# Column sums of x by small matmuls, a snapshot ahead of a square, and a block difference on GpSimd, in an eight-core Trainium2 kernel

## The chip, the cores and the metric

The kernel runs on the eight cores of one Trainium2 chip, two dies of four cores (0 to 3 and 4 to 7). All cores run the same program on their own columns of the output. The metric is the device time of the slowest core, in microseconds (us), as the median of several runs. A core has TensorE (PE), VectorE (DVE), ScalarE (ACT), GpSimd (POOL) and SyncE (SP), each with its own queue, executed in order, and 16 DMA engines that all queues feed.

## The reference, cut to what matters

```
x: (2, 4096, 4096)                       # 8192 rows of 4096
xn = layernorm(x)                        # (x - mean) / sqrt(var + 1e-5), by row
attn = einsum('ds,td->st', w1, w2) * sparse_mask
y = gelu(einsum('bds,st->bdt', xn, attn) + b2)          # exact gelu
f = einsum('bsh,oh->bso', xn, W * block_mask)
out = x + y + f
```

Each core computes 512 of the 4096 columns of y and of f. The layernorm is taken out of the products: with r the reciprocal deviation and m the mean of a row, xn times A is r (x A) - r m (column sums of A). So the products run on raw x in bf16, and each row needs its mean and its mean square.

## The kernel before

The rows are 64 tiles of 128. A prologue (to about 250 us) builds A, the masked product of the weights, in SBUF; both right-hand matrices (A and the masked W) then stay there. Tiles 0 to 5 are computed plainly: a product Y and a product F each, of 32 matmuls of 128x128 by 128x512. The other 58 tiles go in 29 pairs, tile a (even) and tile b (odd), by a Winograd form of the two-by-two product: seven products of 16 matmuls each instead of eight. The two tiles of a pair are the two halves of the left matrix, each tile's 4096 columns being two blocks of 2048 (`a[0]`, `a[1]`, `b[0]`, `b[1]`). The left-hand sums are

```
S1 = b0 + b1      S2 = S1 - a0      S4 = a1 - S2      S3 = a0 - b0 (written over b0)
```

and the right-hand combinations T1 to T4 are made once. Results C11, C12 (tile a) and C21, C22 (tile b) are sums of products that accumulate in three PSUM banks. Where a bank is needed in two results, ScalarE copies it on the way (a snapshot, scaled by r) to one of three buffers, and GpSimd adds the snapshot to the slot of that result. The bank itself goes on accumulating. The last step of a result is VectorE's final (L734), bank times r plus slot.

Order of the work for pair p, each engine's queue written out by hand:

- TensorE: P1 (after its fourth matmul the group product), P4 of the pair before, P6, P5, P7, P3, P2. P6 waits for the snapshot of C11, P7 for that of C12 and for S3, P3 for that of C22.
- VectorE: final C11 of p-1, the group chain, sum_1 of p+1 (L679), the sum of the columns of S1 by row (L668), final C21 of p-1, the sum of squares of tile b of p+1 (L653), sum_2 (L688), sum_4 (L696), sum_3 (L703), the sum of S4 (L668), the sum of squares of tile a (L653), finals C22 and C12 of p.
- ScalarE: Gelu C11 of p-1, two preparations (minus r m times the column sums, L858), snapshot C11, the square of tile b of p+1 (L827, fp32 out to a buffer that both tiles of a pair use in turn), two preparations, Gelu C21 of p-1, snapshot C12, half the square of tile a (L835), snapshot C22, the other half (L837), Gelu C22, Gelu C12. The square of a tile needs VectorE to have summed the one before.
- GpSimd: the root of the group, the Gelu sum of C11 (L1034), preparation sums of C22, C12, C11 (L1015), snapshot sum of C11 (L1025), preparation sum and Gelu sum of C21, snapshot sums of C12 and C22, the load of tile b of p+2 (L982, 1 MB in fp32, cast to bf16 on the way), Gelu sum C22, the load of tile a of p+2, Gelu sum C12.
- SyncE: the stores of the results and the loads of bias and residual into the six slots (L1145, L1146), one after the other; a slot is loaded again when its store has landed.

The group product (L423, L429) adds over the columns of the array what VectorE has summed by row: k = 0, 1 of `S4v` are the sums of squares of the tiles, k = 2, 3 the sums of S4 and S1. As S1 + S4 = a0 + a1 and S1 = b0 + b1, a second round of matmuls adds S1's sum to S4's. VectorE's group chain (L715 to L724) makes r and r m of it, and GpSimd the root in its middle. A load of x into a block waits until the last product that reads the block is done: that of tile b for P7, that of tile a for P2. The tiles 0 to 5 have their column sums from TensorE: eight matmuls with 32 columns of weights at four places of the array (`x_sums`, L377), and VectorE sums the bank (L660).

## Time and profile before

| what | value |
|---|---|
| time, median of three runs | 1198.17 us (1194.52 to 1204.35) |
| the profiled execution | 1200.08 us, its slowest core (2) spans 1198.5 us |
| spans of the eight cores | 1168.0 to 1198.5 us |
| busy share, TensorE | 88% |
| busy share, VectorE | 68% |
| busy share, GpSimd | 47% |
| busy share, ScalarE | 35% |

The profile is that of the slowest core. Busy shares are over the whole span, and in the first 250 us VectorE and ScalarE have little to do. A row of a timeline is: start in us, length in us, engine, line, operation, what it writes and reads, how many in a row, and in brackets how long the engine stood idle before it and what ended that. A matmul's length includes its way through the array, so one after another they start closer together than their length.

### The profile page before, as it was taken

How to read it: one execution, taken by the hardware profiler on the slowest of the kernel's cores; microseconds unless marked ns; L12 is line 12 of the kernel's file. 1: busy time of each engine (PE TensorE's matmuls, PEld its weight loads, DVE VectorE, ACT ScalarE, POOL GpSimd, SP SyncE). 2: the span in 40 equal slices, each digit the busy share in tenths (PEclk: the TensorE clock that was granted, in tenths of full speed). 3: DMA queues.
4: the chain of work that ended last, by engine and by line, in shares of the span. 5: the costliest groups of instructions: out<-in, count | busy, mean ns of one | idle time of the engine just before them, and what ended most of it. 6: DMA issues, size and time to landing. Idle time of an engine off the chain costs nothing.

```text
span 1198.5 us, 16103 instructions; the slowest of 8 cores (1168.0 to 1198.5 us)
## 1 busy us (share of the span) xinstructions
PE 1060.7 (88%) x5228; PEld 521.1 (43%) x5228; DVE 821.0 (68%) x591; ACT 417.2 (35%) x434; POOL 566.6 (47%) x534
## 2 busy tenths in 40 slices
PE   3769999999894899999889999989999999988897
PEld 1324444444342344444444444444444444444443
DVE  0003112226577988898989889888989899998881
ACT  0000000004242455544444444445554544444441
POOL 2111111132324566565666655656656666556653
PEclk9899999999997999999999999999999999999999
DMA  7999999999966466665666566666666655666641
GB/s 104 195 172 202 186 188 183 190 180 220 243 119 144 103 137 140 142 124 123 137 128 128 127 137 142 134 128 141 140 140 136 133 124 128 136 129 137 135 101 41
DMA packets 84034, 173.02 MB, mean 144 GB/s; under 512 B 8560, under 2 KB 56176, under 8 KB 81264
## 3 DMA queue, kind: packets, MB, share of 16 engines
q0 software_dynamic: 27408, 113.26, 55.4%
q1 hardware_dynamic: 56544, 58.74, 16.1%
q8 instruction: 43, 0.70, 0.2%
q14 instruction: 39, 0.32, 0.1%
HBM read 262.14 MB, written 16.78 MB: 233 GB/s over the span
## 4 chain that ended last, share of the span: by engine, by line
PE 43%; DMA 21%; DVE 11%; issue 11%; POOL 6%; ACT 5%; SPq 0%; ACTq 0%; DVEq 0%; POOLq 0%
PE ps L447 30%; PE ps L534 10%; DMA M<-w_in 9%; DMA M<-x_in 5%; DVE S L653 4%; DMA AW<-W_in 4%; DVE tr L734 3%; ACT M L827 2%; DMA out_t<-tr 2%; DMA tr<-xres_in 2%; POOL tr L1025 2%; ACT sn L869 1%; ACT pr L858 1%; POOL stt L990 1%; PE ps L519 1%
## 5 line engine op out<-in xcount | busy, mean ns | idle before, releaser
L447 PE MATMUL ps<-AW,M 128*128 128x512 bf16 x1856 | 420.0, 383 | 13.2 <-ACT sn L869 11.5
L447 PE MATMUL ps<-TT,M 128*128 128x512 bf16 x1392 | 310.9, 380 | 21.9 <-ACT sn L869 20.3
L653 DVE TENSOR_REDUCE S<-M 128x128 f32<-128x4096 f32 x64 | 282.3, 4410 | 26.3 <-ACT M L827 26.3
L447 PEld LDWEIGHTS ps<-AW,M 128*128 128x128 bf16 x1856 | 206.4, 114 | 209.8 <-issue 32.1
L1015 POOL TENSOR_TENSOR tr<-tr,pr 128x512 f32<-128x512 f32 x128 | 193.8, 1526 | 184.9 <-DMA tr<-xres_in 129.4
L447 PEld LDWEIGHTS ps<-TT,M 128*128 128x128 bf16 x1392 | 155.8, 113 | 172.2 <-issue 35.8
L827 ACT ACTIVATE M<-M 128x4096 f32<-128x4096 bf16 x36 | 130.2, 3616 | 272.5 <-PE ps L534 251.4
L534 PE MATMUL ps<-M 128*128 128x512 bf16 x832 | 183.0, 383 | 6.8 <-DMA M<-w_in 6.8
L1034 POOL TENSOR_TENSOR tr<-tr 128x256 f32<-128x256 f32 x116 | 110.9, 957 | 145.0 <-ACT tr L875 144.4
L589 DVE TENSOR_TENSOR AW<-ps,tr 128x512 bf16<-128x512 f32 x32 | 20.0, 684 | 207.6 <-PE ps L534 204.6
L875 ACT ACTIVATE tr<-tr 128x256 f32<-128x256 f32 (+1 forms) x122 | 51.8, 425 | 273.9 <-DVE tr L734 273.9
L1025 POOL TENSOR_TENSOR tr<-tr,sn 128x512 f32<-128x512 f32 x87 | 135.9, 1575 | 5.3 <-ACT sn L869 1.1
L668 DVE TENSOR_REDUCE S<-M 128x128 f32<-128x2048 bf16 x58 | 132.2, 2279 | 3.0
L534 PEld LDWEIGHTS ps<-M 128*128 128x128 bf16 x832 | 81.6, 99 | 108.3 <-issue 13.0
L858 ACT ACTIVATE pr<-cs,stt 128x512 f32<-128x512 f32 x128 | 85.6, 713 | 123.3 <-DVE stt L724 114.6
L950 POOL DMA_DIRECT2D M<-w_in x62 | 33.0, 535 | 189.6 <-PE ps L534 138.9
L734 DVE SCALAR_TENSOR_TENSOR tr<-ps,stt,tr 128x512 f32<-128x512 f32 x128 | 90.1, 738 | 31.0 <-PE ps L447 18.0
L835 ACT ACTIVATE M<-M 128x2048 f32<-128x2048 bf16 x28 | 53.6, 1916 | 76.2 <-DVE S L653 76.2
L519 PE MATMUL ps<-M 128*128 128x512 bf16 x192 | 49.2, 419 | 30.5 <-PEq L200 16.6
L696 DVE TENSOR_TENSOR M<-M 128x2048 bf16<-128x2048 bf16 x29 | 60.3, 2079 | 3.0
L869 ACT ACTIVATE sn<-ps,stt 128x512 f32<-128x512 f32 x87 | 58.3, 670 | 4.2 <-PE ps L447 4.2
L423 PE MATMUL ps<-S,oned 128*32 128x128 f32 x256 | 14.0, 288 | 51.0 <-DVE S L653 51.0
(63 smaller groups left out, 594.8 us busy)
## 6 DMA issues: line engine op xcount, KB each, us to landing
M<-x_in POOLq DMA_DIRECT2D x63, 1024.0 KB, 10.3
M<-w_in POOLq DMA_DIRECT2D x72, 512.0 KB, 22.5
tr<-b_in SPq DMA_DIRECT2D x116, 128.0 KB, 2.3
tr<-xres_in SPq DMA_DIRECT2D x116, 128.0 KB, 2.4
out_t<-tr SPq DMA_DIRECT2D x116, 128.0 KB, 2.3
tr<-sm_in SPq DMA_DIRECT2D x16, 512.0 KB, 13.2
TT<-fm_in POOLq DMA_DIRECT2D x8, 512.0 KB, 41.4
AW<-W_in POOLq DMA_DIRECT2D x8, 512.0 KB, 50.5
```

Source lines behind the costliest of these rows:

```text
L447: m = t.matmul(out[:, :], bchunk(blk, c), rhs(b_name, c), start=(first and c == 0), stop=(last and c == HC - 1), skip_group_check=True)
L519: i = t.matmul(ps[b * 4 + j][:, :], w1s[:, n % 8, dd, j * 128:(j + 1) * 128], w2T32[:, d, :], start=(d == 0), stop=False)
L534: i = t.matmul(ps[(b % 2) * 4 + j][:, :], w1s[:, n % 8, dd, j * 128:(j + 1) * 128], w2T32[:, d, :], start=(d == 0), stop=(d == SC - 1))
L653: v.tensor_reduce(S4v[:, i // 2 % 2, i % 2, :], xsq.rearrange("p (h k l) -> p k h l", h=8, l=4), AX.XY, ALU.add).then_inc(s_sum, 1)
L668: v.tensor_reduce(S4v[:, group_of(p) % 2, k, :], block(place[name, p][0]).rearrange("p (h k l) -> p k h l", h=4, l=4), AX.XY, ALU.add).the ...
L734: v.scalar_tensor_tensor(slot(u), bank(u)[:, :], rstd(unit_tile(u)), slot(u), ALU.mult, ALU.add).then_inc(fin, 1)
L827: s.activation(square_out(i), x_whole(i), AF.Square).then_inc(x_sq, 1)
L858: s.activation(dst, src, AF.Identity, scale=nmr(unit_tile(u))).then_inc(prep, 1)
L869: s.activation(snap_buf(n), src[:, :], AF.Identity, scale=rstd(unit_tile(u))).then_inc(snap, 1)
L1015: g_.tensor_tensor(slot(u), slot(u), prep_buf(n), ALU.add).then_inc(pre_op, 1)
L1025: g_.tensor_tensor(slot(u), slot(u), snap_buf(n), ALU.add).then_inc(sn_op, 1)
L1034: g_.tensor_tensor(slot_right(u), slot_right(u), slot_left(u), ALU.add).then_inc(out_op, 1)
```

## The change

Four things. The sums over the columns of S1 and S4 are made by TensorE as for the plain tiles: four matmuls each with 32 columns of weights (`pair_sums`), S1's starting bank 6 and S4's adding to it, so that the bank holds the sum for tile b after the first and the sum for tile a after the second; VectorE sums the bank over its columns each time. The group product needs no second round. S3 goes from VectorE to GpSimd in four pieces of 512 columns, two before and two after the load of tile b (around the snapshot sum of C22). ScalarE takes the snapshot of C22 ahead of the square of tile a, which is whole again. And VectorE's order changes: sum_2 follows sum_1, and the sums of the two banks stand later.

```diff
             def group_product(g):
...
                 last = {0: ("q0", "x1", "q1"), 1: ("x3", "q3"), 2: ("q5", "x5")}.get(
-                    g, (f"q{tile_a(g - 3)}", ))
+                    g, (f"q{tile_a(g - 3)}", ("S4", g - 3)))
...
-                if g >= 3:
-                    for j in range(4):
...
+            def pair_sums(p, name):
+                if name == "S1":
+                    t.wait_ge(s_op, 3 * p + 1)
+                    if p == 0:
+                        t.wait_ge(fin, fin_no["F", 2])
+                    else:
+                        t.wait_ge(s_sum, sum_no["S4", p - 1])
+                else:
+                    t.wait_ge(s_op, 3 * p + 3)
+                    t.wait_ge(s_sum, sum_no["S1", p])
+                for h in range(4):
+                    at = 32 * h
+                    m = t.matmul(ps[6][at:at + 32, :], oneb[:, 0:32],
+                                 block(place[name, p][0])[:, h * 512:(h + 1) * 512],
+                                 start=(name == "S1"), stop=(name == "S4"),
+                                 tile_position=(0, at), skip_group_check=True)
+                m.then_inc(xp_mm, 1)
...
                 run(C, place["S1", p][0], "T1", True, False)
+                if p + 1 < NP:
+                    pair_sums(p + 1, "S1")
...
-                t.wait_ge(s3_op, p + 1)
+                t.wait_ge(s3_op, 4 * p + 4)
...
                 run(C, place["S4", p][0], "B22", False, True)
+                if p + 1 < NP:
+                    pair_sums(p + 1, "S4")
...
             y_product(5)
+            pair_sums(0, "S1")
             f_product(5)
+            pair_sums(0, "S4")
...
             def pair_x_stat(p, name):
                 k = {"S1": 3, "S4": 2}[name]
-                v.wait_ge(s_op, 3 * p + (1 if name == "S1" else 3))
+                v.wait_ge(xp_mm, 2 * p + (1 if name == "S1" else 2))
                 counted((name, p))
                 v.tensor_reduce(S4v[:, group_of(p) % 2, k, :],
-                                block(place[name, p][0]).rearrange(
-                                    "p (h k l) -> p k h l", h=4, l=4),
-                                AX.XY, ALU.add).then_inc(s_sum, 1)
+                                ps[6].ap().rearrange("p (k l) -> p k l", l=4),
+                                AX.X, ALU.add).then_inc(s_sum, 1)
...
             square_stat(5)
-            sum_1(0)
-            pair_x_stat(0, "S1")
             final(("F", 2))
             final(("F", 3))
+            sum_1(0)
             group_chain(2)
             square_stat(tile_b(0))
             sum_2(0)
             sum_4(0)
-            sum_3(0)
-            pair_x_stat(0, "S4")
             final(("Y", 4))
             final(("F", 4))
+            pair_x_stat(0, "S1")
             square_stat(tile_a(0))
             final(("Y", 5))
+            pair_x_stat(0, "S4")
...
                 if p + 1 < NP:
                     sum_1(p + 1)
-                    pair_x_stat(p + 1, "S1")
+                    sum_2(p + 1)
                 if p > 0:
                     final(("C21", p - 1))
                 if p + 1 < NP:
                     square_stat(tile_b(p + 1))
-                    sum_2(p + 1)
                     sum_4(p + 1)
-                    sum_3(p + 1)
-                    pair_x_stat(p + 1, "S4")
+                    pair_x_stat(p + 1, "S1")
                     square_stat(tile_a(p + 1))
                 final(("C22", p))
                 final(("C12", p))
+                if p + 1 < NP:
+                    pair_x_stat(p + 1, "S4")
...
                 snapshot(("C12", p))
+                snapshot(("C22", p))
                 if p + 1 < NP:
-                    square_halves(tile_a(p + 1), lambda: snapshot(("C22", p)))
-                else:
-                    snapshot(("C22", p))
+                    square(tile_a(p + 1))
...
+            def sum_3(p, k):
+                if k == 0:
+                    g_.wait_ge(s_op, 3 * p + 1)
+                    g_.wait_ge(x_ld[tile_a(p) % 8], x_count(tile_a(p)))
+                    g_.wait_ge(x_sq, square_no[tile_b(p)])
+                a, b = block(place["a", p][0]), block(place["b", p][0])
+                at = slice(512 * k, 512 * (k + 1))
+                g_.tensor_tensor(b[:, at], a[:, at], b[:, at], ALU.subtract).then_inc(s3_op, 1)
...
             add_prep(("F", 5))
+            for k in range(4):
+                sum_3(0, k)
             x_load(tile_b(1))
             add_gelu(("F", 4))
             x_load(tile_a(1))
...
                 add_snap(("C12", p))
+                if p + 1 < NP:
+                    sum_3(p + 1, 0)
+                    sum_3(p + 1, 1)
                 add_snap(("C22", p))
                 if p + 2 < NP:
                     x_load(tile_b(p + 2))
+                if p + 1 < NP:
+                    sum_3(p + 1, 2)
+                    sum_3(p + 1, 3)
                 add_gelu(("C22", p))
```

All other waits for S3 count four steps a pair instead of one.

## Rows read from the trace of the kernel before

**Rows 1.** The spans and clocks, median of each die's cores.

```profile
die 0 (median of its cores): 1195.0 us, clock 0.979
die 1 (median of its cores): 1177.1 us, clock 0.980
```

**Rows 2.** Groups by line on TensorE: count | busy us, mean ns | idle before.

```profile
L447 PE MATMUL ps<-TT,M 128*128 128x512 bf16 x1392 | 310.9, 380 | 21.9 <-ACT sn L869 20.3
...
L423 PE MATMUL ps<-S,oned 128*32 128x128 f32 x256 | 14.0, 288 | 51.0 <-DVE S L653 51.0
```

**Rows 3.** L423, group products from 388 us on: first and last start.

```profile
L423 PE MATMUL ps<-S,oned x224: 269/273/397, 415.2 to 1162.3; 128*32 128x128 f32 x112
```

**Rows 4.** Timeline of TensorE in the prologue, around one set of column sums.

```profile
276.61 0.61 PE L377 MATMUL ps<-M,oneb 128*32 128x512 bf16 x8
277.16 7.10 PE L353 MATMUL ps<-AW,M 128*128 128x512 bf16 x32
```

**Rows 5.** Timeline of VectorE in one pair, 885 to 913 us.

```profile
885.48 2.05 DVE L734 SCALAR_TENSOR_TENSOR tr<-ps,stt,tr 128x512 f32<-128x512 f32 x3
...
890.65 1.23 DVE L679 TENSOR_TENSOR M<-M 128x2048 bf16<-128x2048 bf16 x1
...
896.34 4.42 DVE L653 TENSOR_REDUCE S<-M 128x128 f32<-128x4096 f32 x1 [1.41 <-ACT M L827]
```

**Rows 6.** Timeline of GpSimd in the same pair.

```profile
887.56 0.74 POOL L982 DMA_DIRECT2D M<-x_in  x1
888.32 0.74 POOL L1034 TENSOR_TENSOR tr<-tr 128x256 f32<-128x256 f32 x1
...
898.89 1.28 POOL L1015 TENSOR_TENSOR tr<-tr,pr 128x512 f32<-128x512 f32 x1 [4.64 <-DMA tr<-xres_in]
...
901.87 1.93 POOL L1015 TENSOR_TENSOR tr<-tr,pr 128x512 f32<-128x512 f32 x1 [0.28 <-DMA tr<-xres_in]
903.76 1.72 POOL L1034 TENSOR_TENSOR tr<-tr 128x256 f32<-128x256 f32 x1
905.44 3.49 POOL L1025 TENSOR_TENSOR tr<-tr,sn 128x512 f32<-128x512 f32 x2
908.86 0.76 POOL L982 DMA_DIRECT2D M<-x_in  x1
```

**Rows 7.** Time to landing of the x loads issued at 887.56, then 915.1.

```profile
DMA to landing us min/median/max: 10.8/10.8/10.8
...
DMA to landing us min/median/max: 10.6/10.6/10.6
```

**Rows 8.** Time to landing of residual loads issued at 890.8, then 899.5.

```profile
DMA to landing us min/median/max: 8.0/8.0/8.0
...
DMA to landing us min/median/max: 2.2/2.2/2.2
```

**Rows 9.** Groups by line and shape: VectorE, ScalarE, GpSimd.

```profile
L668 DVE TENSOR_REDUCE S<-M 128x128 f32<-128x2048 bf16 x58 | 132.2, 2279 | 3.0
L827 ACT ACTIVATE M<-M 128x4096 f32<-128x4096 bf16 x36 | 130.2, 3616 | 272.5 <-PE ps L534 251.4 <-DVE S L653 15.3 <-DMA M<-x_in 5.8
L703 DVE TENSOR_TENSOR M<-M 128x2048 bf16<-128x2048 bf16 x29 | 56.2, 1937 | 0.0
L1008 POOL TENSOR_TENSOR AW<-AW,TT 128x512 bf16<-128x512 bf16 x8 | 9.0, 1146 | 4.4 <-DMA AW<-W_in 4.4
L660 DVE TENSOR_REDUCE S<-ps 128x128 f32<-128x512 f32 x6 | 4.1, 685 | 5.6 <-PE ps L377 5.6
```

**Rows 10.** Timeline of GpSimd, two snapshot sums beside VectorE's L668.

```profile
1156.04 2.50 POOL L1025 TENSOR_TENSOR tr<-tr,sn 128x512 f32<-128x512 f32 x2
```

**Rows 11.** Timelines of VectorE and GpSimd at the start of the pair loop.

```profile
364.41 0.75 DVE L734 SCALAR_TENSOR_TENSOR tr<-ps,stt,tr 128x512 f32<-128x512 f32 x1 [5.54 <-POOL tr L1015]
...
397.87 4.41 DVE L653 TENSOR_REDUCE S<-M 128x128 f32<-128x4096 f32 x1
...
377.32 0.76 POOL L982 DMA_DIRECT2D M<-x_in  x1
```

More of the change, by code:

```diff
@@ L160, in build_program @@
         xs_mm = sem("xs_mm")
+        xp_mm = sem("xp_mm")
         small_mm = sem("small_mm")
@@ L241, in build_program @@
         sum_list = ["q0", "x0", "x1", "q1", "x2", "x3", "q2", "q3", "q4", "x4", "x5", "q5"]
-        sum_list += [("S1", 0), "q7", ("S4", 0), "q6"]
+        sum_list += ["q7", ("S1", 0), "q6", ("S4", 0)]
         for p in range(1, NP):
-            sum_list += [("S1", p), f"q{tile_b(p)}", ("S4", p), f"q{tile_a(p)}"]
+            sum_list += [f"q{tile_b(p)}", ("S1", p), f"q{tile_a(p)}", ("S4", p)]
         sum_no = {n: k + 1 for k, n in enumerate(sum_list)}
@@ L423, in group_product @@
                     m = t.matmul(ps[7][at:at + 32, 0:128], oned[:, 0:32],
-                                 S4v[:, g % 2, :, at:at + 32], start=True, stop=(g < 3),
+                                 S4v[:, g % 2, :, at:at + 32], start=True, stop=True,
                                  tile_position=(0, at))
-                if g >= 3:
-                    for j in range(4):
-                        at = 32 * j
-                        m = t.matmul(ps[7][at:at + 32, 64:96], oned[:, 0:32],
-                                     S4v[:, g % 2, 3, at:at + 32], start=False, stop=True,
-                                     tile_position=(0, at))
-                m.then_inc(small_mm, 1)
+                m.then_inc(small_mm, 1)
+            def pair_sums(p, name):
[15 more added lines that the diff above has]
+                m.then_inc(xp_mm, 1)
             def rhs(name, c):
@@ L676, in sum_1 @@
                 if after["S1", p][1] >= 0:
-                    v.wait_ge(s3_op, after["S1", p][1] + 1)
+                    v.wait_ge(s3_op, 4 * after["S1", p][1] + 4)
                 b0, b1 = place["b", p]
@@ L685, in sum_2 @@
                 if after["S2", p][1] >= 0:
-                    v.wait_ge(s3_op, after["S2", p][1] + 1)
+                    v.wait_ge(s3_op, 4 * after["S2", p][1] + 4)
                 v.wait_ge(s_op, 3 * p + 1)
@@ L693, in sum_4 @@
                 if after["S4", p][1] >= 0:
-                    v.wait_ge(s3_op, after["S4", p][1] + 1)
+                    v.wait_ge(s3_op, 4 * after["S4", p][1] + 4)
                 v.wait_ge(s_op, 3 * p + 2)
@@ L697, in sum_4 @@
                                 block(place["S2", p][0]), ALU.subtract).then_inc(s_op, 1)
-            def sum_3(p):
-                v.wait_ge(x_sq, square_no[tile_b(p)])
-                v.wait_ge(s_op, 3 * p + 1)
-                a, b = block(place["a", p][0]), block(place["b", p][0])
-                v.tensor_tensor(b, a, b, ALU.subtract).then_inc(s3_op, 1)
             def step(i):
@@ L830, in square_out @@
                 return xsq if i < NSTD else xsq.rearrange("p (b n) -> p b n", b=2)
-            def square_halves(i, between):
-                square_free(i)
-                b0, b1 = place[x_name(i)]
-                s.activation(xsq[:, 0:BL], block(b0), AF.Square)
-                between()
-                s.activation(xsq[:, BL:2 * BL], block(b1), AF.Square).then_inc(x_sq, 1)
             def prepare(u):
@@ L972, in x_load @@
                         g_.wait_ge(st_set, group_of(owner) + 1)
-                        g_.wait_ge(s3_op, owner + 1)
+                        g_.wait_ge(s3_op, 4 * owner + 4)
                     else:
```

## The prediction

> **What bounds the kernel now.** I read the clocks of the cores first, then the waits of TensorE, the groups by line, one pair of tiles in the order of time on each engine, and last how long the transfers take to land. The two dies differ by 18 us at the same granted clock, so the slow cores are not slow for their clock [rows 1]. TensorE waits in two places of the pair loop: at the group product for a row sum of VectorE (L653), and after it for ScalarE's snapshot [rows 2]. From 415.2 to 1162.3 us there are 28 group products (eight of these matmuls each, one product a pair), so a pair takes 747.1/27 = 27.67 us [rows 3]. TensorE's own work is less: 112 matmuls at 7.10/32 = 0.222 us make 24.9 us [rows 4], and a group product adds 14.0/32 = 0.44 [rows 2].
>
> So the question is what else takes 27.67. VectorE is the first candidate. After the last sum of squares its three final operations stand back to back (885.48), which shows that they were late, and it waits only 1.41 us in the middle, for ScalarE's square [rows 5]. The second candidate is a ring that goes through the transfers, and it is just as long. I follow it on GpSimd [rows 6]. The a tile's load is issued at 887.56 and lands 10.8 us later, at 898.36 [rows 6, 7]. A residual load of 128 KB issued at 890.8, while that tile is on its way, lands only after 8.0 us, at 898.8; the next one, issued when the tile is in, takes 2.2 [rows 8]. GpSimd's preparation of C11 starts at 898.89, straight behind it. Then come the snapshot, the preparation of C21, a Gelu sum and two snapshot sums, and at 908.86 the next b tile's load [rows 6]. Its a tile, issued at 915.1, lands 10.6 later, at 925.7 [rows 7]. Landing to b load is 10.5 us, b load to the next a landing 16.8: together 27.3, a whole pair. That both rings are full is the key to this change: VectorE can be relieved without the pair getting shorter.
>
> **The change part by part, for one pair.**
>
> VectorE. Two sums over bf16 blocks (L668, 2.28 each) become two sums of a PSUM bank of 512 columns; those of L660 are the same operation, 0.685 each. S3 (L703, 1.94) leaves the engine [rows 9]. Together 2 x 2.28 + 1.94 - 2 x 0.685 = 5.1 us less. If VectorE alone set the pair, it would fall to TensorE's 26.0 (below) and 28 pairs would give back 28 x 1.67 = 47 us.
>
> TensorE. Eight matmuls with 32 columns of weights are added. The same set of eight in the prologue takes 276.61 to 277.16, 0.55 us, instead of 8 x 0.222, so four go side by side [rows 4]. A set of four costs 0.3 to 0.5, and there are two; the group product loses its second round, 0.1 to 0.2. Net 0.4 to 0.9, I take 0.7, which makes TensorE's work 24.9 + 0.4 + 0.7 = 26.0, still 1.7 below the pair; it falls into the wait at the group product. Between the matmuls of full width the set leaves no gap that counts. The Trainium skill (TensorEngine Tiling, Key Properties) states that changing the tiling mode drains the TensorE, which speaks against two changes of mode more in each pair; the 0.55 already holds one way in and one out, so the rule adds nothing to the sum. Both new sets also wait: that of S1 for sum_1 and that of S4 for the sum of S1's bank. Behind the second stands P2 in TensorE's queue. By the order below, S1's sum is done 9.2 us after the a landing and P3 ends later, so it costs nothing; if S1's sum came 1 us late, P2 would be 1 us late and the wait at the group product would swallow it.
>
> ScalarE. The snapshot of C22 stands ahead of the square, which becomes one instruction of 3.62 [rows 9] instead of two halves round it. It waits for P5, which is over before the square can start: the square must have VectorE's sum over the b tile. At nothing, then. If that sum were early, the square would be held for P5.
>
> The order on VectorE is what counts. sum_2 needs the a tile. Before, it came after the b tile's sum of squares (896.34 + 4.42), 2.4 us after the landing at 898.36, so the landing was covered. Now it follows sum_1 (890.65 + 1.23) [rows 5] and VectorE stands until the landing, with the final of C21, both sums of squares and all the rest behind it. Who waits for those: ScalarE's Gelu of C21, behind which the snapshot of C12 is queued, on which P7 waits. From the landing on: sum_2 1.3, the final 0.7, sum of squares b 4.4, ScalarE's square of the a tile 3.6 with 0.2 for the hand-over (sum_4 and S1's bank, 2.8, lie under it), sum of squares a 4.4, and then from the final of C22 to the a load 2.1, as from 885.48 to 887.56 [rows 5, 6], and 10.7 to the landing. That is **27.4 us**: a new ring, with 5.1 us of relief inside it already counted.
>
> GpSimd. Four pieces of 512 columns are added; L1008 is such an operation and takes 1.15 [rows 9], alone. 4.6 us a pair is well under what this engine has free, but two of the pieces are ahead of the b load. So the ring of the transfers changes like this. It loses what VectorE's two-input operations cost GpSimd now: 1.93 against 1.28 for the preparation, 1.72 against 0.74 for the Gelu sum, and 3.49 against 2.50 for two snapshot sums, the 2.50 being from the one pair in which they don't meet [rows 6, 10]; 2.6 in all. It gains 2.3 for two pieces, and something for sum_2 and sum_4, which still meet this stretch: nothing at best, 2.2 at worst (both as dear as those they replace). I take 1.1, since sum_4 begins 6.4 us after the landing and meets the pieces, and sum_2 meets only the first preparation. Landing to b load becomes 10.5 - 2.6 + 2.3 + 1.1 = 11.3. For b load to a landing I take 16.6: the a load follows some 5 us behind the b load and not 6.2, but both tiles share the transfer engines, so little is won. Sum **27.9 us**, against 27.67 now. Its bounds are 10.2 + 15.9 = 26.1 (no meeting at all, and the a load takes its 10.8 behind a closer b load) and 12.4 + 17.0 = 29.4 (all meetings, and a 16.8 that varies by a little).
>
> On this ring the Trainium skill would have it otherwise (DMA: Bandwidth & Descriptors, Queues, rings and completion order): the transfer engines take turns between the queues a packet at a time. By that a small load beside a big one would land soon, the GpSimd stretch would start before the landing, and only the VectorE ring would be left. The trace does not agree: 8.0 us beside the tile, 2.2 without it [rows 8].
>
> The start of the loop. sum_1 of pair 0 goes from a place where VectorE then idled 5.54 us for GpSimd to one behind it, 1.3 lost, while 5.1 are saved further on [rows 11]. Between them TensorE's set for S1 and the last F product wait for sum_1; that F product has room, as nothing needs it before VectorE is through. The first group product comes about 1 us sooner. But the b load of pair 1 (377.32) now stands behind four pieces, 5.5 us with meetings, so its a tile lands at about 399.5 instead of 394.6, and sum_2 waits for it: the sum of squares b starts near 401.6 instead of 397.87 [rows 11]. With 5.1 less behind it and 1.5 more for the whole square, the second group product is some 1 us later than its 415.2. Net +1. The tail has no new work.
>
> **The sum.** The pair loop costs 28 x (27.9 - 27.67) = +6, the start +1. The profiled execution took 1200.1 with a span of 1198.5; it becomes 1207, and as it lay 1.9 above the median of the runs, I predict **1205 us**.
>
> **The rivals.**
>
> Faster: the transfers give more than I grant. What speaks for it: on die 1 the same program is 18 us quicker at the same clock [rows 1], and the two rings hang on landings. If the a load lands in 9.5 instead of 10.7 and the b load to a landing takes 15.7, the rings are 26.2 and 27.0, and the slowest core gets 28 x 0.67 = 19 us back less the start's 1: 1180. With half the meetings gone too it is 26.45 a pair and 1165; between them 1176. The skill's rule on taking turns would end here too. Against it: the landing times are of the core that sets the time, and nothing is taken off the transfers. Decides from 27.25 a pair on. Chance 0.25.
>
> Slower: GpSimd's stretch before the b load grows. Two-input work on both engines at once makes each slower; the pieces of S3 meet sum_4, and those after the b load can meet the next finals' Gelu sum, ahead of the a load. If sum_4 and the pieces cost what the three do now (2.2) and b load to landing stays 16.8, the ring is 12.4 + 16.8 = 29.2, and 28 x 1.53 = 43 us more, with the start 1242; at half of it 1221. Decides from 28.1 on. Against it: sums with one input (L668, L653) don't slow GpSimd, as the 2.50 shows [rows 10], and those fill most of VectorE's time now. Chance 0.33.
>
> That the change doesn't do what it says, VectorE being relieved but TensorE bound, would be seen in no wait at the group product and a pair of 26.0: 1152. It needs the a tile to land before VectorE reaches sum_2, some 5 us earlier; no row gives that. Chance under 0.02, inside the first rival's.
>
> **How the numbers follow.** Within 1%, which is about what a measurement of this kernel can tell from no change, 0.42, my forecast. Faster by more 0.25, slower by more 0.33. The range takes in most of the first rival (down to 1172) and more than half of the second (up to 1230), which leaves out 0.1 on either side.
>
> **What would show it.** VectorE's idle time ahead of L688 (sum_2's line, before it none) should be 4 to 6 us a pair and end at a landing of x; that is the step on which all rests. TensorE's wait at the group product stays, 1.5 to 2 us a pair, now released by a sum of a PSUM bank. GpSimd is busy about 21 us a pair. The landing of the a tile to the b load is 11 to 12 us. If VectorE does not wait for x at L688, or the b load comes 10 us or less after the landing, I am wrong towards faster; if pieces of S3 take 1.7 or more each, towards slower.

## The result and the profile after

Over 21 runs of each kernel, taken side by side, the changed kernel takes 1.0097 times as long as the kernel before, with a 95% interval of [1.0067, 1.0128]. On the median of 1198.2 us that is 1209.8 us, 11.6 us slower, against the 1205 that was forecast: inside its range, and at the upper edge of "within 1%"; the interval reaches beyond that edge. (The plain median of the 21 runs is 1216.8 us, because it holds executions that one die disturbed; the ratio leaves them out.)

The two profiled executions are closer together than that: 1199.5 us after, at the low end of its runs (1199.0 to 1266.9), against 1200.1 before, which lay in the upper half of its own (1188.1 to 1205.4). So the traces show where the time is, and the size of the loss comes from the comparison. The profiled pair of executions doesn't show the loss.

The first view is again that of the clocks, the median core of each die.

```profile
die 0 (median of its cores): 1193.4 us, clock 0.982
die 1 (median of its cores): 1189.0 us, clock 0.984
```

The clock is the same or a little higher. The die that was quick at 1177.1 [rows 1] takes 12 us more, the other has kept its time. Next the groups by line and shape: count | busy us, mean ns | idle time before them and what ended it. L707 is sum_2, L698 sum_1, L688 the sums of a PSUM bank, L442 the new column sums, L1048 the pieces of S3, L1029 the snapshot sums.

```profile
L707 DVE TENSOR_TENSOR M<-M 128x2048 bf16<-128x2048 bf16 x29 | 36.4, 1256 | 113.3 <-DMA M<-x_in 105.0 <-PE ps L461 8.4
L698 DVE TENSOR_TENSOR M<-M 128x2048 bf16<-128x2048 bf16 x29 | 50.4, 1737 | 58.6 <-DMA M<-x_in 56.9 <-PE ps L461 1.7
L688 DVE TENSOR_REDUCE S<-ps 128x128 f32<-128x512 f32 x58 | 39.4, 679 | 0.0
...
L442 PE MATMUL ps<-M,oneb 128*32 128x512 bf16 x232 | 23.2, 389 | 8.5 <-DVE S L688 5.7 <-DVE M L698 2.8
...
L1048 POOL TENSOR_TENSOR M<-M 128x512 bf16<-128x512 bf16 x116 | 153.5, 1345 | 0.6
L1029 POOL TENSOR_TENSOR tr<-tr,sn 128x512 f32<-128x512 f32 x87 | 112.8, 1296 | 6.4 <-ACT sn L874 2.2
```

VectorE is relieved as meant: 655.9 us busy instead of 821.0. But it now waits 105.0 us in all for the a tile at sum_2, 3.6 a pair, and 56.9 us for the b tile at sum_1, 2.0 a pair. S3, which was 56.2 us on VectorE [rows 9], takes 153.5 on GpSimd, and this engine is busy 669.5 us instead of 566.6. The group products of TensorE (L424, one product of eight matmuls a pair) say what a pair costs.

```profile
L424 PE MATMUL ps<-S,oned x224: 269/273/298, 413.1 to 1162.0; 128*32 128x128 f32 x112
```

That is 748.9/27 = 27.74 us a pair, where it was 27.67 [rows 3]. TensorE's waits in the loop have only changed their releaser: us in total, times, longest.

```profile
PE ps L424 <- DVE S L688: 33.8, 24, 2.9
...
PE ps L461 <- ACT sn L874: 23.7, 22, 4.7
```

The wait at the group product was 51.0 us for the sum of squares [rows 2]; it is 33.8 for the bank sum. Now one pair on VectorE, in order of time; it stands beside the pair of [rows 5].

```profile
891.68 1.89 DVE L698 TENSOR_TENSOR M<-M 128x2048 bf16<-128x2048 bf16 x1 [1.54 <-DMA M<-x_in]
897.04 1.23 DVE L707 TENSOR_TENSOR M<-M 128x2048 bf16<-128x2048 bf16 x1 [3.47 <-DMA M<-x_in]
898.19 0.74 DVE L747 SCALAR_TENSOR_TENSOR tr<-ps,stt,tr 128x512 f32<-128x512 f32 x1
898.85 4.41 DVE L673 TENSOR_REDUCE S<-M 128x128 f32<-128x4096 f32 x1
903.17 2.22 DVE L715 TENSOR_TENSOR M<-M 128x2048 bf16<-128x2048 bf16 x1
...
907.08 4.42 DVE L673 TENSOR_REDUCE S<-M 128x128 f32<-128x4096 f32 x1 [1.08 <-ACT M L839]
911.41 1.40 DVE L747 SCALAR_TENSOR_TENSOR tr<-ps,stt,tr 128x512 f32<-128x512 f32 x2
```

And the same pair on GpSimd, to be laid beside [rows 6].

```profile
886.77 0.74 POOL L986 DMA_DIRECT2D M<-x_in  x1 [0.20 <-issue]
...
897.48 1.93 POOL L1019 TENSOR_TENSOR tr<-tr,pr 128x512 f32<-128x512 f32 x1 [2.77 <-DMA tr<-xres_in]
...
904.27 3.26 POOL L1048 TENSOR_TENSOR M<-M 128x512 bf16<-128x512 bf16 x2
907.49 1.28 POOL L1029 TENSOR_TENSOR tr<-tr,sn 128x512 f32<-128x512 f32 x1
908.70 0.76 POOL L986 DMA_DIRECT2D M<-x_in  x1
909.49 2.27 POOL L1048 TENSOR_TENSOR M<-M 128x512 bf16<-128x512 bf16 x2
912.81 0.72 POOL L1038 TENSOR_TENSOR tr<-tr 128x256 f32<-128x256 f32 x1 [1.05 <-ACT tr L880]
913.48 0.74 POOL L986 DMA_DIRECT2D M<-x_in  x1
```

The a loads of this pair and the next, issued at 886.77 and 913.48, land after these times.

```profile
DMA to landing us min/median/max: 10.0/10.0/10.0
...
DMA to landing us min/median/max: 12.3/12.3/12.3
```

The a tile lands at 896.8. VectorE's sum_2 starts at 897.04, and the final of C21 and both sums of squares stand in line behind it, up to the a load at 913.48: 16.7 us. GpSimd's stretch starts at 897.48 and ends with the b load at 908.70: 11.9 us after the landing. Two pieces of S3 beside sum_4 take 3.26, the next two, beside a sum of squares, 2.27. The last view is the chain that ended last, followed back over this pair and the one before: start, length, what.

```profile
859.03 10.75 DMA M<-x_in
...
870.08 0.06 DVE M L707
...
872.39 0.68 ACT sn L874
...
873.31 7.07 PE ps L461 x32
...
885.85 0.61 DVE S L688
...
886.60 0.43 PE ps L424 x8
...
912.25 0.43 ACT tr L880
...
913.48 12.32 DMA M<-x_in
```

It runs from a landing at 869.78 through sum_2, the final and Gelu of C21, the snapshot of C12, TensorE's products and the bank sum to the group product (16.8 us), then through a pair of TensorE's own work (24.8), a final and a Gelu to the a load (2.1), and 12.3 us to the landing at 925.80. That is 56.0 us for two pairs, 28.0 for each. TensorE is in the ring, though it stands still for only 2 us a pair. This is not the way that the forecast took. That one went through VectorE alone, over both sums of squares. In this pair the two ways end together: the last of TensorE's products is done at 911.37, and VectorE's second sum of squares at about the same time, before its final at 911.41. The view follows one of them and can't tell which would be the longer if the other were shortened.

### The profile page after: what moved, and what is told of

Its sections match the earlier page's. It is cut to its first block, busy times and chain, and to the rows that moved or that the text cites. A ratio compares the mean times of both kernels' runs of the same rounds, so it can differ in the third digit from the quotient of the medians.

```text
span 1197.9 us, 16307 instructions; the slowest of 8 cores (1184.2 to 1197.9 us)
## 1 busy us (share of the span) xinstructions
PE 1080.2 (90%) x5228; PEld 520.9 (43%) x5228; DVE 655.9 (55%) x562; ACT 420.1 (35%) x406; POOL 669.5 (56%) x650
## 4 chain that ended last, share of the span: by engine, by line
PE 50%; DMA 28%; issue 8%; POOL 6%; DVE 4%; ACT 2%; DVEq 0%; SPq 0%; POOLq 0%; ACTq 0%
PE ps L461 33%; DMA M<-x_in 15%; PE ps L552 14%; DMA M<-w_in 5%; DMA AW<-W_in 4%; DVE tr L747 3%; DMA out_t<-tr 2%; DMA tr<-xres_in 2%; POOL M L1048 1%; ACT sn L874 1%; POOL tr L1029 1%; PE ps L584 1%; PE ps L442 1%; POOL tr L1038 1%; ACT tr L880 1%
## 5 line engine op out<-in xcount | busy, mean ns | idle before, releaser
L461 PE MATMUL ps<-AW,M 128*128 128x512 bf16 x1856 | 424.8, 385 | 19.1 <-ACT sn L874 19.1
L839 ACT ACTIVATE M<-M 128x4096 f32<-128x4096 bf16 x64 | 232.0, 3626 | 356.6 <-DMA M<-x_in 266.2
L461 PE MATMUL ps<-TT,M 128*128 128x512 bf16 x1392 | 307.4, 381 | 4.7 <-ACT sn L874 4.7
L1019 POOL TENSOR_TENSOR tr<-tr,pr 128x512 f32<-128x512 f32 x128 | 191.4, 1507 | 183.7 <-DMA tr<-xres_in 143.7
L1048 POOL TENSOR_TENSOR M<-M 128x512 bf16<-128x512 bf16 x116 | 153.5, 1345 | 0.6
L1029 POOL TENSOR_TENSOR tr<-tr,sn 128x512 f32<-128x512 f32 x87 | 112.8, 1296 | 6.4 <-ACT sn L874 2.2
L1038 POOL TENSOR_TENSOR tr<-tr 128x256 f32<-128x256 f32 x116 | 88.5, 763 | 44.9 <-ACT tr L880 44.3
L747 DVE SCALAR_TENSOR_TENSOR tr<-ps,stt,tr 128x512 f32<-128x512 f32 x128 | 92.7, 743 | 33.6 <-PE ps L461 21.5
L707 DVE TENSOR_TENSOR M<-M 128x2048 bf16<-128x2048 bf16 x29 | 36.4, 1256 | 113.3 <-DMA M<-x_in 105.0
L698 DVE TENSOR_TENSOR M<-M 128x2048 bf16<-128x2048 bf16 x29 | 50.4, 1737 | 58.6 <-DMA M<-x_in 56.9
L537 PE MATMUL ps<-M 128*128 128x512 bf16 x192 | 48.8, 416 | 30.5 <-PEq L201 16.7
L715 DVE TENSOR_TENSOR M<-M 128x2048 bf16<-128x2048 bf16 x29 | 52.5, 1811 | 0.1
```

The source lines that it names most:

```text
L461: m = t.matmul(out[:, :], bchunk(blk, c), rhs(b_name, c), start=(first and c == 0), stop=(last and c == HC - 1), skip_group_check=True)
L747: v.scalar_tensor_tensor(slot(u), bank(u)[:, :], rstd(unit_tile(u)), slot(u), ALU.mult, ALU.add).then_inc(fin, 1)
L839: s.activation(square_out(i), x_whole(i), AF.Square).then_inc(x_sq, 1)
L1019: g_.tensor_tensor(slot(u), slot(u), prep_buf(n), ALU.add).then_inc(pre_op, 1)
L1029: g_.tensor_tensor(slot(u), slot(u), snap_buf(n), ALU.add).then_inc(sn_op, 1)
L1038: g_.tensor_tensor(slot_right(u), slot_right(u), slot_left(u), ALU.add).then_inc(out_op, 1)
```

## The experiments

All ratios are to the kernel before, with their 95% intervals. A pair is (last minus first group product)/27 of the slowest core, read from the same view as above. Diffs are against the changed kernel where nothing else is said.

| kernel | first, last group product | pair us | median us | ratio |
|---|---|---|---|---|
| before | 415.2, 1162.3 | 27.67 | | 1 |
| changed | 413.1, 1162.0 | 27.74 | 1216.8 | 1.0097 [1.0067, 1.0128] |
| 1 sum_2 back | 412.2, 1150.2 | 27.33 | 1187.7 | 0.9889 [0.9850, 0.9928] |
| 2 S3 behind the b load | 415.0, 1140.1 | 26.86 | 1177.7 | 0.9812 [0.9770, 0.9854] |
| 3 both | 410.6, 1143.0 | 27.13 | 1174.6 | 0.9794 [0.9744, 0.9843] |
| 4 before, sum_2 ahead | 414.7, 1182.0 | 28.42 | 1219.3 | 1.0157 [1.0114, 1.0199] |
| 5 column sums alone | 410.3, 1131.4 | 26.71 | 1169.2 | 0.9776 [0.9738, 0.9814] |
| 6 before, S3 on GpSimd | 409.0, 1153.9 | 27.59 | 1190.6 | 0.9969 [0.9942, 0.9996] |
| 7 both, a load first | 407.6, 1154.5 | 27.66 | 1193.6 | 0.9986 [0.9965, 1.0007] |
| 8 as 7, two pieces after the root | 408.5, 1130.8 | 26.75 | 1166.8 | 0.9743 [0.9692, 0.9794] |
| 9 as 8, Gelu sum first | 408.6, 1117.4 | 26.25 | 1153.7 | 0.9597 [0.9566, 0.9629] |
| 10 half of each a load | 415.0, 1109.1 | 25.71 | 1146.8 | 0.9531 [0.9479, 0.9583] |
| 11 square in halves | 414.6, 1193.4 | 28.84 | 1234.8 | 1.0284 [1.0236, 1.0331] |

**Runs 1 to 3: which ring.** The theory has two rings with the landing of a in them, VectorE's through sum_2 and GpSimd's through the pieces ahead of the b load. Each edit opens one.

```diff
                     sum_1(p + 1)
-                    sum_2(p + 1)
                 if p > 0:
                     final(("C21", p - 1))
                 if p + 1 < NP:
                     square_stat(tile_b(p + 1))
+                    sum_2(p + 1)
                     sum_4(p + 1)
```

> The changed kernel with VectorE's sum_2 back behind the sum of squares of tile b, the rest unchanged. My theory (two rings through the transfers, both about 27.5 to 27.9 us a pair): this opens only the ring in which sum_2 stands waiting for the a tile. The other one, landing of the a tile, GpSimd's sums with two pieces of S3, b load, next landing, stays and now has both sum_2 and sum_4 beside GpSimd's work: 11.9 to 12.4 plus 15.5, so 27.0 to 27.9 a pair and 1185 to 1208 us. Rival (sum_2's place alone takes the gain away): with the landing covered the pair falls to TensorE's own work of 26.0, about 1150 to 1160 us.

It took 0.9889, near the lower end of what was expected (1187.7 us of 1185 to 1208). The wait has left sum_2 and part of it has come back at sum_1, as the view of waits of this kernel shows.

```profile
DVE M L698 <- DMA M<-x_in: 83.2, 26, 4.4
...
PE ps L424 <- DVE S L688: 36.0, 22, 4.1
```

So the place of sum_2 costs 1.0097/0.9889 = 2.1%, more than the whole loss, and with it gone the pair still takes 27.3. On core 7 the a load now follows the b load by 3.5 to 3.7 us in every pair, with the last two pieces and a Gelu sum between them: it waits for GpSimd's own queue. Second, the pieces:

```diff
                 add_snap(("C12", p))
-                if p + 1 < NP:
-                    sum_3(p + 1, 0)
-                    sum_3(p + 1, 1)
                 add_snap(("C22", p))
                 ...
                     x_load(tile_b(p + 2))
                 if p + 1 < NP:
+                    sum_3(p + 1, 0)
+                    sum_3(p + 1, 1)
                     sum_3(p + 1, 2)
                     sum_3(p + 1, 3)
```

> The changed kernel with all four pieces of S3 on GpSimd behind the load of tile b instead of two ahead of it. My theory: landing of the a tile to b load falls from 11.9 to about 9.5 us, but VectorE still waits at sum_2 for the a tile, and that ring is 27.4 with an a load of 10.7 us: 26.9 to 27.4 a pair, 1180 to 1200 us, VectorE's wait at sum_2 still 4 us or more a pair. Rival (GpSimd's stretch before the b load is the bound, not sum_2): the pair falls by the whole 2.3 us, 1140 to 1155 us.

It took 0.9812, a little better than expected. The b load now comes 9.6 us after the landing, as a mean of the 26 pairs on core 7, and all four pieces run at 1.155 us each, away from sum_4. The stretch from the landing to the a load is the same as in the changed kernel, 16.9; what has become shorter is the a load's landing, 10.0 as a mean instead of 10.9, with 7.3 us instead of 4.9 between the two loads. Both edits together:

> Both edits together: sum_2 behind the sum of squares of tile b, and the four pieces of S3 behind the b load. My theory: both rings are open, 9.7 plus 15.5 to 16 makes 25.2 to 25.7, and TensorE's own 26.0 or a little more is what is left: 26.0 to 26.6 a pair, 1150 to 1170 us, and TensorE's wait at the group product under 0.6 us a pair. Rival (the transfer engines themselves are the bound): the pair stays over 27 us, 1185 us or more.

This missed, 1174.6 us instead of 1150 to 1170. It took 0.9794, no better than run 2 alone within the intervals, and 27.1 a pair. TensorE hardly waits for the bank sum any more (7.3 us in all), so VectorE's ring is open; what holds the pair is seen on GpSimd (core 0, beginning just after a landing).

```profile
827.66 1.27 POOL L1019 TENSOR_TENSOR tr<-tr,pr 128x512 f32<-128x512 f32 x1 [4.23 <-DMA tr<-xres_in]
...
836.87 0.76 POOL L986 DMA_DIRECT2D M<-x_in  x1
837.65 4.49 POOL L1048 TENSOR_TENSOR M<-M 128x512 bf16<-128x512 bf16 x4
842.11 0.72 POOL L1038 TENSOR_TENSOR tr<-tr 128x256 f32<-128x256 f32 x1
842.78 0.74 POOL L986 DMA_DIRECT2D M<-x_in  x1
```

From the b load to the a load it does not stand still: the a load is late because the engine is busy, not because VectorE's final is. That is a third ring, from the landing through the whole of GpSimd's stretch to the a load (15.1 from 827.66) and the load's landing; as means of this core the two are 15.7 and 11.2. I had not written it down.

**Runs 4 to 6: the three parts one by one.** Run 4 takes the kernel before and moves sum_2 ahead, nothing else.

```diff
                     pair_x_stat(p + 1, "S1")
+                    sum_2(p + 1)
                 if p > 0:
                     final(("C21", p - 1))
                 if p + 1 < NP:
                     square_stat(tile_b(p + 1))
-                    sum_2(p + 1)
```

> The kernel before with one thing changed: VectorE's sum_2 stands ahead of the final of C21 and of the sum of squares of tile b, as in the changed kernel; column sums, S3 and the snapshot as before. My theory: VectorE waits for the a tile with everything behind it, and the 5.1 us of relief are missing, so the ring is sum_2 1.3, final 0.7, squares 4.4, sum_4 2.1, S3 1.9, sum of S4 2.3, squares 4.4, to the a load 2.1, landing 10 to 10.7: 29.2 to 29.9 a pair, 1238 to 1260 us. Rival (the place of sum_2 costs nothing, VectorE's work only moves): 1190 to 1202 us.

The direction is right, the size is not: 1.0157 where 1238 us, 1.03 at least, was expected. The wait is there (90.6 us in all at sum_2, ended by x landing), and a pair takes 28.4 instead of 29.2 or more. On core 4 the landing took 10.0 us, as granted; the stretch from it to the next a load took 18.4, where the terms of the sum make 19.2. Run 5 is the reverse: the changed kernel with S3 back on VectorE as one instruction behind sum_4, and sum_2 behind the b tile's sum of squares. What remains of the change are the column sums on TensorE and the snapshot ahead of the square.

> The kernel before with the column sums on TensorE (and the snapshot ahead of the square) alone: S3 stays one operation on VectorE and sum_2 stands where it stood. GpSimd is as before. My theory: VectorE is relieved by 3.2 us and GpSimd has nothing ahead of either load, so landing to b load is 10.5 and b load to landing 15.5 to 16.3: 26.0 to 26.8 a pair, 1158 to 1175 us. Rival (VectorE's work was not the matter, the transfers set the pair at 27.3 in any case): within 1% of the kernel before, 1184 to 1208.

It took 0.9776, 1169.2 us, inside what was expected. Run 6 is the kernel before with S3 on GpSimd in the places of the change, and nothing else of it; the pieces replace this:

```diff
                     sum_4(p + 1)
-                    sum_3(p + 1)
                     pair_x_stat(p + 1, "S4")
```

> The kernel before with S3 on GpSimd in four pieces alone, two ahead of and two behind the b load; column sums, snapshot and the place of sum_2 as before, VectorE relieved by 1.9 us. My theory (after the first runs: GpSimd's whole stretch from the landing of the a tile to the next a load is on a ring): landing to b load 12.3 to 13, then the b load, two pieces and a Gelu sum make 16.5 to a load, plus 10.3 to 11 to land: 27.0 to 27.8 a pair, 1188 to 1210 us, no gain. Rival (VectorE alone is the bound): 1.5 us a pair less, 1150 to 1165 us.

0.9969: under half a per cent, as expected. The steps one behind another: from run 5 (0.9776), S3 on GpSimd gives run 1 (0.9889), 1.2% slower, and sum_2 ahead gives the changed kernel (1.0097), 2.1% slower. The column sums on TensorE, with the snapshot's new place, earn 2.2%; the two other parts lose 3.3%.

**Runs 7 to 9: an order that keeps the relief.** To shorten the third ring, run 7 takes run 3 and issues the a load ahead of the Gelu sum of C22.

```diff
-                add_gelu(("C22", p))
                 if p + 2 < NP:
                     x_load(tile_a(p + 2))
+                add_gelu(("C22", p))
                 add_gelu(("C12", p))
```

> e3_both with the load of the a tile ahead of GpSimd's Gelu sum of C22. In e3_both the stretch from landing to a load has no idle time left, 15.6 us. My theory: it gets shorter by that sum, 0.7 us, and the pair with it: 26.2 to 26.5, 1152 to 1167 us. Rival (the transfers are full, 11.4 us for an a load because both overlap more): the a load starts earlier and lands when it did, 1170 to 1178 us.

It missed by 2% and more: 0.9986. Now the store of C22, which follows its Gelu sum, is issued behind the big load instead of ahead of it. Three views of core 0: the sync queue (the store L1143 and the next residual load L1166), and the time to landing of the a load issued at 766.27 and of the store at 767.68; below them GpSimd.

```profile
767.68 0.34 SPq L1143 DMA_DIRECT2D out_t<-tr  x1
...
779.50 0.43 SPq L1166 DMA_DIRECT2D tr<-xres_in  x1
```

```profile
DMA to landing us min/median/max: 12.6/12.6/12.6
...
DMA to landing us min/median/max: 11.4/11.4/11.4
```

```profile
782.12 1.91 POOL L1019 TENSOR_TENSOR tr<-tr,pr 128x512 f32<-128x512 f32 x1 [5.77 <-DMA tr<-xres_in]
```

The store lands at 779.1, just behind the a tile (778.9); only then does the queue issue the residual load, and GpSimd's stretch starts 3.2 us after the landing instead of at it. Run 8 keeps the a load first, and moves the last two pieces of each pair, which stood behind the b load, into the next iteration, behind the root and the Gelu sum of C11, where GpSimd waits for residual loads anyway.

```diff
                     add_gelu(("C11", p - 1))
+                    sum_3(p, 2)
+                    sum_3(p, 3)
```

> e7 with the last two pieces of S3 moved into the next pair, behind the root and the Gelu sum of C11, where GpSimd waits for the residual load. Landing to a load is then 12.8 to 13.5 us of GpSimd's work, and what is left is the release of the block by P2. My theory: 26.0 to 26.4 a pair, TensorE's own work, 1148 to 1160 us. Rival (transfers full): no further gain on e7; or sum_1, which waits for the pieces, holds VectorE up: 1165 us or more.

It took 0.9743, 1166.8 us, with the store still behind the big load. That is 2.4% better than run 7 and still outside the 1148 to 1160 that were expected; of the rivals written down, the time is the one at which sum_1 holds VectorE up (1165 or more). Whether it does, this run was not asked. Run 9 puts the Gelu sum of C22 back ahead of the a load and keeps the rest of run 8.

> e8 with GpSimd's Gelu sum of C22 ahead of the a load again, so that the store of C22 is issued before the a tile fills the transfer engines. What e7 showed: with the a load first the store lands some 11 us later and the residual load of C11 behind it holds GpSimd up for 5.8. My theory: the a load is 0.7 later than in e8 but the small transfers are through earlier: 25.9 to 26.3 a pair, 1143 to 1158 us. Rival (the order of store and a load does not matter, e7 lost by something else): the same as e8 or 0.2 to 0.7 us a pair worse, 1166 to 1180 us.

It took 0.9597, as expected: 4.0% faster than the kernel before and 5.0% faster than the changed one (0.9597/1.0097 = 0.950), the best order found here. On core 0 TensorE works through the pair shown without a wait, one group product to the next 25.55 us apart, and here the a load waits for TensorE to free its place and no longer for VectorE's or GpSimd's queue.

```profile
805.63 0.43 PE L424 MATMUL ps<-S,oned 128*32 128x128 f32 x8
...
831.18 0.43 PE L424 MATMUL ps<-S,oned 128*32 128x128 f32 x8
```

```profile
805.51 0.74 POOL L986 DMA_DIRECT2D M<-x_in  x1 [0.92 <-PE ps L461]
```

**Run 10: is the landing in the ring?** The changed kernel, in which the a load brings half a tile. It leaves out the other half: half of tile a's columns keep what the block held before, so the results are not those of the reference, and only the time is of use.

```diff
+                elif i > tile_b(1) and (i - NSTD) % 2 == 0:
+                    b0 = place[x_name(i)][0]
+                    g_.dma_start(out=block(b0), in_=x_in[i, :, 0:2048]).then_inc(x_ld[i % 8], 16)
```

> The changed kernel, but from pair 2 on the load of tile a brings only its first block (512 KB); the second block keeps what it held, so half of tile a's columns are not those of the tile. Instructions on the engines are the same. It lands in about 6 us instead of 10.7. My theory (the landing of the a tile is a link of the ring at which sum_2 waits): the pair falls by all that TensorE leaves, from 27.9 to 26.0 to 26.3, 1146 to 1160 us. Rival (an order between the engines sets the pair and the transfer only fills a wait): 1190 us or more.

0.9531, at the lower end of what was expected. Every engine does the work of the changed kernel in its order, only the transfer is smaller, and 25.7 a pair is within 0.2 of TensorE's own time (run 9). So nearly the whole of what the changed kernel takes above that hangs on the transfers. It is mostly the a tile's landing, but not purely: with 512 KB less in each pair the b tile and the small transfers have the engines more to themselves too, and this run can't part the two. The half loads landed after 6.9 to 9.7 us, 7.8 as the median, not the 6 I had written.

**Run 11: the snapshot's place.** The changed kernel with the square of the a tile in two halves round the snapshot of C22, as before.

```diff
-                snapshot(("C22", p))
                 if p + 1 < NP:
-                    square(tile_a(p + 1))
+                    square_halves(tile_a(p + 1), lambda: snapshot(("C22", p)))
```

> The changed kernel with ScalarE's square of tile a in two halves round the snapshot of C22 again. My theory: nothing rests on it, since the snapshot's P7 is still running when the square starts and ScalarE is 0.2 us longer; but the snapshot now waits for VectorE's sum over the b tile, 6.4 us after the a landing, plus half a square, 8.4, while P3 wants it 7.0 after the landing: P3 1.5 us late at most, half of it swallowed by the wait at the group product. Within 0.7% of the changed kernel with a lean to slower, 1203 to 1222 us. Rival (the order helps as little as it costs): exactly the changed kernel's time, 1204 to 1210; second rival (P3 is on the ring): 1 us a pair and more, 1230 us or above.

It missed: 1.0284, a pair of 28.8 instead of 27.7, and 1234.8 us, which is what the second rival gave (P3 is on the ring). Core 6 shows why; first ScalarE, then TensorE.

```profile
887.49 1.91 ACT L847 ACTIVATE M<-M 128x2048 f32<-128x2048 bf16 x1 [3.33 <-DVE S L673]
889.31 0.67 ACT L881 ACTIVATE sn<-ps,stt 128x512 f32<-128x512 f32 x1
```

```profile
890.23 3.62 PE L461 MATMUL ps<-AW,M 128*128 128x512 bf16 x16 [1.81 <-ACT sn L881]
```

The half square waits for VectorE's sum over the b tile, which itself stands behind sum_2 and the landing; the snapshot behind it comes at 889.31, and the product that needs it, P3, starts 1.81 us late. TensorE's waits for snapshots in this kernel are 73.7 us in all, where the changed kernel has 23.7. About one us a pair is what the new place of the snapshot is worth once sum_2 stands ahead. A part of it can be the clock: from 780 to 1130 us the granted clock of core 6 is 0.98 here, and 1.00 on core 1 of the changed kernel, which on TensorE's 25 us a pair would be at most half a us. No run parts the two.

## Why the prediction was right or wrong

**The place of the loss: right.** Relief of VectorE does not shorten the pair, and the larger part of that is sum_2, which uncovers a landing. VectorE's wait there was to be 4 to 6 us a pair; it is 3.6 as a mean over all pairs and 4.0 over the 26 with a wait, at the low end, since 2.0 more a pair are spent at sum_1 on the b tile, a wait I had not priced. Run 1 gives the price of the place, 2.1%; run 4 shows the same step alone on the kernel before, 1.6%. The pieces of S3 ahead of and behind the b load are the rest (run 5 against run 1, 1.2%).

**VectorE's ring: the stretch right, the landing a little short.** I had 16.7 us from the landing to the next a load, and the pair above has 16.7 (896.8 to 913.48); over core 1 it is 16.9 as a mean and never under 16.7. The same least stretch, 16.7, stands on all eight cores, which is the best sign that this ring holds the pair. For the landing I had taken 10.7, and it is 10.9 as a mean of the core, from 9.4 to 12.5. Together that is 27.7 (16.86 and 10.88), against the 27.4 of the sum. The b load is now 4.9 us ahead of the a load as a mean, where it was 6.1 before, and the two overlap for longer. That this lengthens the landing fits run 2 (7.3 us ahead, landing 10.0) and run 1 (3.6 ahead, 11.2) but not run 3 (5.9 ahead, 11.2), so it is not shown.

**The ring of the transfers: not as hard a ring as I made it.** Landing to b load is 11.9 us as a mean (11.3 predicted), b load to the next a landing 15.8 (16.6). That these two add up to the pair, 27.7, says nothing for the ring: from one landing to the next is a pair, wherever it is cut in two. The terms themselves are the test. The first was 10.9 as a mean of the kernel before, not the 10.5 of the one pair that I read, so it grew by 1.0 where I forecast 0.8. Its meetings of two-input operations were 1.1 us in my sum and are 1.6 in the pair shown: 1.93 instead of 1.28 for the preparation beside sum_2, and 3.26 instead of 2.27 for two pieces beside sum_4. The second term I took as nearly fixed. It is not: it is 14.4 to 15.8 on the cores of this kernel and 17.3 in run 2, where the b load comes 2.3 us earlier and the pair gets only 0.9 shorter. An earlier b load lets the a tile land sooner; it does not carry the next landing along with it. What ties GpSimd to the pair more firmly is the ring that I missed, through its whole queue to the a load (below).

**The forecast of 27.9 a pair** stands against 27.74 on the slowest core, by group products and by landings. The change forecast was +0.23 us a pair and the two profiled executions give +0.07; the +1% comes from the comparison of runs, which are spread more widely than that. So the mechanism is borne out by runs 1, 2 and 10, while that the time came out within 0.4% of 1205 is in part luck.

**The start: wrong.** I had the group product of pair 0 about 1 us sooner and that of pair 1 about 1 us later than its 415.2, net +1. The first came at 381.22 instead of 386.44, 5.2 sooner, and the second at 413.1, 2.1 sooner. On these executions the start gave 2 us back; they are different cores, and the term is small against the spread of the runs.

```profile
386.44 0.66 PE L423 MATMUL ps<-S,oned 128*32 128x128 f32 x8 [13.51 <-DVE S L653]
```

```profile
381.22 0.43 PE L424 MATMUL ps<-S,oned 128*32 128x128 f32 x8
```

**ScalarE, "at nothing": right for the new place, incomplete as a reason.** I asked only whether P5 would be over before the square. I did not ask what the old place would cost in the new order. It would cost 1.9% (1.0284/1.0097). That P7, P3 and the bank sum are in the ring that the chain shows is the likely reason, with the clock of run 11 as the part that stays open. The price I put in the sum was that of the new place, which has indeed no wait worth the name (the snapshot at 900.30 in this pair waited 0.28 us for TensorE), so the total was not harmed; but a reader who followed me would have thought this part could be left out.

**TensorE: close.** A set of four column-sum matmuls takes 0.34 us from its start to the next product's (0.3 to 0.5 predicted), and TensorE's own pair is 25.5 in run 9, where I had 26.0. The Trainium skill (TensorEngine Tiling (Array Packing), Key Properties) states that changing the tiling mode drains the TensorE; no run here shows such a drain apart, and whatever there is of it is inside that 0.34.

**GpSimd: one ring missed.** Pieces at 1.345 us as a mean, 1.15 where they meet nothing. I called 4.6 us a pair "well under what this engine has free". By busy share that holds. But free time lies ahead of the landing, and from there to the a load the engine is full; run 3 shows that stretch as a bound of its own as soon as the other two rings are open, and run 9, which differs from it only in two pieces moved to where the engine was idle, is 2% quicker (0.9597 against 0.9794).

**The rivals.** The faster one, that the transfers give more than granted, came for one term only: b load to the next a landing is 0.8 us shorter than I allowed, while an a load itself takes 0.2 longer. The slower one, that GpSimd's stretch grows through meetings, came about half way, 11.9 us between the 11.3 of the forecast and its 12.4. The two cancel, which nothing in the forecast foresaw. Run 4 was over-priced as well, 1.5 us a pair or more foreseen and 0.75 measured. The Trainium skill (DMA: Bandwidth & Descriptors, Queues, rings and completion order) states that a transfer engine takes turns between the queues, packet by packet. By that rule small transfers should not wait for the tile. The trace again does not agree: the store in run 7 takes 11.4 us behind the tile.

**Open.** Why die 1, 18 us quicker than die 0 before, is only 4 us quicker after, no run settles. Nor is it shown why an a load takes 10.0 us in one pair and 12.3 in the next.

## What to carry to other kernels

When an engine is relieved, look at each operation that thereby moves ahead of other work, and ask which transfer it waits for; an order that covers a landing can be worth as much as the engine time saved (here 2.1% against 2.2%). Write down every ring from a landing to the issue of the same buffer's next load, one for each engine that stands in it, and compare their lengths; opening one shows the next. Two stretches that together make one round of the loop always add up to the period, so a right total is no proof of the ring: open it and see. Put extra work where its engine waits anyway, and try the small stores and loads ahead of a big load rather than behind it (here 2% between runs 3 and 7).

## What the runs showed of the hardware that was not expected

A small transfer issued while a 1 MB load of x was on its way landed with the big one, not before it, in three pairs: 128 KB took 8.0 us when issued 3.2 us after it [rows 8], 11.4 us when issued 1.4 us after it (run 7), and 4.7 us when issued 5.8 us after it (changed kernel, the residual load at 892.62); 2.2 alone. In these three it landed 0.2 to 0.5 us behind the tile. It does not hold for one issued at nearly the same moment: in the kernel before, a store issued at 887.68, 0.1 us behind the a load, took only 2.7 us and landed 0.3 us behind the b tile that was already on its way. From what distance on a small transfer waits for the big one, no run shows.

Halving a 1 MB load took it from 9 to 13 us down to 7 to 10 (10.9 as a mean of one core, 7.8 as the median in run 10), so in this kernel the time to landing is not in proportion to the size.

Two-input operations of VectorE and GpSimd slow each other at the same moment in this kernel: a piece of S3 goes from 1.13 to 1.63 us beside sum_4, and sum_4 is 2.22 there, where sum_2 alone, an operation of the same shape, is 1.23. Beside sums with one input the pieces stay at 1.12 to 1.16.
